# Third layer's cross attention: padded rotary queries, turning by transposes, and latents of two heads in one product

### What does this kernel compute?

```python
def _L2_xattn_ref(q, kv, seg_id, W_kvc, W_dq, W_uq, W_qr, W_uk, W_kr, W_uv, W_o):
    H, HD = (16, 128)
    KVC, QC, R = (128, 192, 64)
    LOOKBACK = 8
    kv_c = kv @ W_kvc
    q_c = q @ W_dq
    q_nope = (q_c @ W_uq).reshape(b, lq, H, HD).transpose(0, 2, 1, 3)
    q_rope = (q_c @ W_qr).reshape(b, lq, H, R).transpose(0, 2, 1, 3)
    k_nope = (kv_c @ W_uk).reshape(b, lk, H, HD)
    v = (kv_c @ W_uv).reshape(b, lk, H, HD)
    k_rope = kv_c @ W_kr
    q_rope, k_rope = _rope(q_rope, lq), _rope(k_rope, lk)
    scale = 1.0 / np.sqrt(HD + R).astype(np.float32)
    scores = (jnp.einsum('bhqd,bkhd->bhqk', q_nope, k_nope) + jnp.einsum('bhqr,bkr->bhqk', q_rope, k_rope)) * scale
    good = (k_ids <= qs) & (k_ids >= qs - LOOKBACK)
    scores = jnp.where(good[:, None, :, :], scores, NEG)
    attn = jax.nn.softmax(scores, axis=-1)
    out = jnp.einsum('bhqk,bkhd->bqhd', attn, v).reshape(b, lq, H * HD)
    return out @ W_o
```

### What was edited?

The rotary queries go into a tile of 128 rows per head, in which the other head's 64 rows are zero (cleared by GpSimd, filled by four VectorE copies instead of two ScalarE copies), and the rotary product has 128 rows. Scores, masking, maximum and exponentials are signalled head by head. ScalarE multiplies the exponentials by one over their sum; the scaled identity is gone, and the turning is a transpose. The latents of two heads are one product of 224 columns for each chunk. The head products and the output product are interleaved with the last two stages.

```diff
--- before.py
+++ after.py
@@ -1860,19 +1860,17 @@
     qcT = L.sb("qcT", [QP, QN, S])
     qr = place["qr"][:].rearrange("p (h b x) e -> p h b (x e)", h=H, b=2)
     qrot = place["qrot"][:, 0:H, :]
-    qrT = place["qrT"][:].rearrange("p j c t -> p (j c) t")
+    qrZ = L.sb("qrZ", [P, H // 2, 2, S])
     qaT, qnT = place["qaT"], place["qnT"]
     latT, oT = qaT, qnT
     sc = place["sc"][:, 0:4 * SC].rearrange("p (k t) -> p k t", k=4)
     mx, sums = L.sb("mx", [S, 4]), L.sb("sums", [S, 4])
-
-    shares = L.sb("shares", [S, 4, S])
     pT = L.sb("pT", [KC, 4, NKC, S])
-    s = L.sems("small_in var rstd xn xn_turned xnT queries qcT qr_done qr_rot qr_turned qrT qn qnT qa qaT scores scaled exps "
-               "shares p_turned pT lat latT heads oT y x_done stats dve_link")
+    s = L.sems("small_in var rstd xn xn_turned xnT queries qcT qr_done qr_rot zeroed qr_turned qr_in qn qnT qa qaT scores scaled exps "
+               "shares probs p_turned pT lat latT heads oT y x_done stats dve_link")
     bank = g.bank
     PAIR_BANKS = (6, 0, 2, 4)
-    QA_BANKS, OUT_BANKS, Y = (2, 3, 4, 5), (6, 7, 0, 1), bank[2]
+    QA_BANKS, OUT_BANKS, Y = (2, 3, 4, 5), (6, 7, 0, 3), bank[1]
 
     def first_bank(j):
         return PAIR_BANKS[j % 4]
@@ -1910,17 +1908,24 @@
             dve.tensor_tensor(x2, src[:, :, 0, :], sin, ALU.mult)
             link(dve.tensor_tensor(tmp, src[:, :, 1, :], cos, ALU.mult))
             dve.tensor_tensor(x2, x2, tmp, ALU.add).then_inc(s["qr_rot"], 1)
+        for n in range(2):
+            dve.wait_ge(s["qr_turned"], n + 1)
+            for b in range(2):
+                rows = slice(R * b, R * b + R)
+                ins = dve.tensor_copy(qrZ[rows, 4 * n:4 * n + 4, b, :],
+                                      bank[n][rows, 0:4 * S].rearrange("p (m t) -> p m t", m=4))
+            ins.then_inc(s["qr_in"], 1)
         for j in range(STAGES):
             first, ks = first_bank(j), slots(j)
-            dve.wait_ge(s["scores"], j + 1)
             for n in range(2):
-                ins = dve.scalar_tensor_tensor(sc[:, ks.start + n, :], bank[first + n][0:S, 0:SC], SCALE, fill[:], ALU.mult, ALU.add)
-            link(ins)
-            dve.tensor_reduce(mx[:, ks], sc[:, ks, :], AXX, ALU.max, negate=True).then_inc(s["scaled"], 1)
-            dve.wait_ge(s["exps"], j + 1)
-            link(dve.reciprocal(sums[:, ks], sums[:, ks]))
-            dve.tensor_tensor(shares[:, ks, :], g.ident[0:S, 0:S].unsqueeze(1).broadcast_to([S, 2, S]),
-                              sums[:, ks].unsqueeze(2).broadcast_to([S, 2, S]), ALU.mult).then_inc(s["shares"], 1)
+                at = ks.start + n
+                dve.wait_ge(s["scores"], 2 * j + n + 1)
+                link(dve.scalar_tensor_tensor(sc[:, at, :], bank[first + n][0:S, 0:SC], SCALE, fill[:], ALU.mult, ALU.add))
+                dve.tensor_reduce(mx[:, at:at + 1], sc[:, at, :], AXX, ALU.max, negate=True).then_inc(s["scaled"], 1)
+            for n in range(2):
+                at = ks.start + n
+                dve.wait_ge(s["exps"], 2 * j + n + 1)
+                dve.reciprocal(sums[:, at:at + 1], sums[:, at:at + 1]).then_inc(s["shares"], 1)
         dve.wait_ge(s["y"], 1)
         x = g.x[:, 0, :]
         dve.tensor_tensor(x, x, Y[0:S, :], ALU.add).then_inc(s["x_done"], 1)
@@ -1931,6 +1936,11 @@
     def gpsimd(pool):
         pool.wait_ge(s["var"], 1)
         inv_root(pool, g, g.rstd[:, :, 0], s["rstd"])
+        pool.wait_ge(s["rstd"], 1)
+        for b in range(2):
+            rows = slice(R * (1 - b), R * (1 - b) + R)
+            pool.memset(qrZ[rows, :, b, :], 0.0).then_inc(s["zeroed"], 1)
+            pool.wait_ge(s["zeroed"], b + 1)
 
         pool.wait_ge(g.factor_in[0], 16)
         for r in range(1, 8):
@@ -1970,55 +1980,74 @@
                 hd = 4 * n + k
                 ins = pe.matmul(bank[QA_BANKS[n]][:, k * S:(k + 1) * S], wukT[:, hd, :], qnT[:, hd, :], start=True, stop=True)
             ins.then_inc(s["qa"], 1)
-        for j in range(STAGES + 2):
...
-                pe.wait_ge(s["latT"], STAGES - 2)
+
+        def scores(j):
+
+            first = first_bank(j)
+            pe.wait_ge(s["qaT"], j // 2 + 1 if j < 2 else QUADS)
+            pe.wait_ge(s["qr_in"], 1 if j == 0 else 2)
+            if j == 0:
+                pe.wait_ge(s["zeroed"], 2)
+                pe.wait_ge(s["qnT"], QUADS)
+            if j >= 4:
+                pe.wait_ge(s["latT"], j - 3)
+            for n in range(2):
+                out = bank[first + n][0:S, 0:SC]
+                pe.matmul(out, qaT[:, 2 * j + n, :], kvT[:], start=True, stop=False)
+                pe.matmul(out, qrZ[:, j, n, :], krT[:], start=False, stop=True).then_inc(s["scores"], 1)
+
+        def turn(j):
+
+            for n in range(2):
+                pe.wait_ge(s["probs"], 2 * j + n + 1)
+                for k in range(NKC):
+                    ins = pe.transpose(bank[first_bank(j) + n][0:KC, k * S:(k + 1) * S],
+                                       sc[:, slots(j).start + n, k * KC:(k + 1) * KC], g.ident[0:S, 0:S])
+            ins.then_inc(s["p_turned"], 1)
+
+        def latents(j):
+
+            pe.wait_ge(s["pT"], j + 1)
+            for k in range(NKC):
+                ins = pe.matmul(bank[first_bank(j)][:, 0:2 * S].rearrange("p (h t) -> p h t", h=2), kv[:, k, :], pT[:, slots(j), k, :],
+                                start=k == 0, stop=k == NKC - 1)
+            ins.then_inc(s["lat"], 1)
+
+        def heads(n, latT_in):
+
+            pe.wait_ge(s["latT"], latT_in)
             for k in range(4):
                 hd = 4 * n + k
                 ins = pe.matmul(bank[OUT_BANKS[n]][:, k * S:(k + 1) * S], wuv[:, hd * HD:(hd + 1) * HD], latT[:, hd, :], start=True, stop=True)
             ins.then_inc(s["heads"], 1)
+
+        def output(n):
+
+            pe.wait_ge(s["oT"], n + 1)
+            for hd in range(4 * n, 4 * n + 4):
+                ins = pe.matmul(Y[0:S, :], oT[:, hd, :], wo[:, hd, :], start=hd == 0, stop=hd == H - 1)
+            return ins
+
+        for j in range(STAGES):
+            scores(j)
+            if j >= 1:
+                turn(j - 1)
+            if j >= 2:
+                latents(j - 2)
+
+        heads(0, STAGES - 3)
+        heads(1, STAGES - 3)
+        turn(STAGES - 1)
+        latents(STAGES - 2)
         pe.wait_ge(g.weight_in["l2x_wo"], g.weight_all["l2x_wo"])
-        for hd in range(H):
-            if hd % 4 == 0:
-                pe.wait_ge(s["oT"], hd // 4 + 1)
-            ins = pe.matmul(Y[0:S, :], oT[:, hd, :], wo[:, hd, :], start=hd == 0, stop=hd == H - 1)
-        ins.then_inc(s["y"], 1)
+        output(0)
+
+        heads(2, STAGES - 2)
+        latents(STAGES - 1)
+        output(1)
+        heads(3, STAGES)
+        output(2)
+        output(3).then_inc(s["y"], 1)
 
     def scalar(act):
         act.wait_ge(s["xn_turned"], 1)
@@ -2032,27 +2061,44 @@
 
         for n in range(QUADS):
             quad_out(qnT, 4 + n, n, "qn", "qnT")
-        for n in range(2):
-            quad_out(qrT, n, n, "qr_turned", "qrT")
         for n in range(QUADS):
             quad_out(qaT, QA_BANKS[n], n, "qa", "qaT")
-        for j in range(STAGES + 2):
...
-                         g.psum[0:KC, first:first + 2, 0:NKC * S]).then_inc(s["pT"], 1)
+
+        def exps(j):
+            for n in range(2):
+                at = slots(j).start + n
+                act.wait_ge(s["scaled"], 2 * j + n + 1)
+                act.activation(sc[:, at, :], sc[:, at, :], ACT.Exp, bias=mx[:, at:at + 1], accum_out=sums[:, at:at + 1]).then_inc(s["exps"], 1)
+
+        def normed(j):
+            for n in range(2):
+                at = slots(j).start + n
+                act.wait_ge(s["shares"], 2 * j + n + 1)
+                act.activation(sc[:, at, :], sc[:, at, :], ACT.Identity, scale=sums[:, at:at + 1]).then_inc(s["probs"], 1)
+
+        def turned(j):
+            act.wait_ge(s["p_turned"], j + 1)
+            act.copy(pT[:, slots(j)].rearrange("p h k t -> p h (k t)"),
+                     g.psum[0:KC, first_bank(j):first_bank(j) + 2, 0:NKC * S]).then_inc(s["pT"], 1)
+
+        def latents_out(j):
+            act.wait_ge(s["lat"], j + 1)
+            act.copy(latT[:, 2 * j:2 * j + 2, :].rearrange("p h t -> p (h t)"), bank[first_bank(j)][:, 0:2 * S]).then_inc(s["latT"], 1)
+
+        for j in range(STAGES):
+            exps(j)
+            normed(j)
+            if j >= 1:
+                turned(j - 1)
             if j >= 2:
-                act.wait_ge(s["lat"], j - 1)
-                act.copy(latT[:, 2 * j - 4:2 * j - 2, :].rearrange("p h t -> p (h t)"),
-                         bank[first_bank(j - 2)][:, 0:2 * S]).then_inc(s["latT"], 1)
-        for n in range(QUADS):
-            quad_out(oT, OUT_BANKS[n], n, "heads", "oT")
+                latents_out(j - 2)
+        quad_out(oT, OUT_BANKS[0], 0, "heads", "oT")
+        quad_out(oT, OUT_BANKS[1], 1, "heads", "oT")
+        turned(STAGES - 1)
+        latents_out(STAGES - 2)
```

(17 more changed lines are left out.)

### Where does the old version spend its time?

One profiled execution on the slowest core, in us unless ns is written; L12 is line 12 of the kernel. 1 busy time (PEld: TensorE's weight loads), 2 busy tenths in 40 slices (PEclk: granted clock), 3 DMA queues, 4 the chain that ended last, 5 costly groups with the idle time before them and its releaser, 6 DMA issues. The chain is left out here.

```text
span 630.3 us, 6995 instructions; the slowest of 8 cores (617.9 to 630.3 us)
## 1 busy us (share of the span) xinstructions
PE 530.0 (84%) x2610; PEld 320.9 (51%) x2610; DVE 352.6 (56%) x677; ACT 275.2 (44%) x429; POOL 114.3 (18%) x51
## 2 busy tenths in 40 slices
PE   1895996999989799796435897897999879999896
PEld 0362452444458456565223456474666349675652
DVE  5969999998626469983487157355440134230113
ACT  3718670678567338586776013032332013232110
POOL 0533005500000063063113000099100000000000
PEclk9998887999989887667556685895999899759998
DMA  8660000004014399103002999577700493900000
GB/s 241 233 198 37 4 1 1 6 2 135 1 35 151 102 338 340 54 10 116 28 1 72 283 237 348 165 253 259 194 0 1 151 339 147 345 4 0 1 0 15
DMA packets 12690, 76.39 MB, mean 121 GB/s; under 512 B 4369, under 2 KB 5129, under 8 KB 8016
## 3 DMA queue, kind: packets, MB, share of 16 engines
q1 hardware_dynamic: 12240, 75.83, 37.5%
q10 hardware_dynamic: 416, 0.12, 0.1%
HBM read 75.51 MB, written 0.43 MB: 120 GB/s over the span
## 5 line engine op out<-in xcount | busy, mean ns | idle before, releaser
L116 POOL TENSOR_TENSOR row_rstd<-row_rstd,const_mhalf 112x1 f32<-112x1 f32 x12 | 6.6, 549 | 353.4 <-DVE row_rstd L124 353.4
L790 PE MATMUL psum<-weights,l0f_ident 128*128 128x512 bf16 x225 | 55.8, 398 | 10.1 <-DVE weights L639 10.1
L639 DVE TENSOR_SCALAR weights<-weights 128x1024 bf16<-128x1024 bf16 (+1 forms) x115 | 46.8, 471 | 2.7 <-PE psum L790 2.2
L869 ACT ACTIVATE l0f_signs<-weights,l0f_threshold 128x1024 bf16<-128x1024 bf16 (+1 forms) x45 | 45.6, 1100 | 3.6 <-PE psum L783 3.6
L869 ACT ACTIVATE weights<-weights,l0f_threshold 128x1024 bf16<-128x1024 bf16 x40 | 42.5, 1148 | 3.0 <-POOL weights L584 3.0
L790 PEld LDWEIGHTS psum<-weights,l0f_ident 128*128 128x128 bf16 x225 | 22.6, 102 | 40.1 <-DVE weights L639 13.4
L584 POOL TENSOR_TENSOR weights<-weights,l0f_rscale 128x1024 bf16<-128x1024 bf16 (+1 forms) x16 | 33.6, 2121 | 31.6 <-DVE l0f_rscale L662 31.6
L783 PE MATMUL psum<-l0f_signs,l0f_half_step 128*128 128x512 bf16 x85 | 23.9, 425 | 13.3 <-ACT l0f_signs L869 13.3
L1938 POOL TENSOR_TENSOR weights<-weights 128x2048 f32<-128x2048 f32 x7 | 31.7, 4535 | 10.6 <-DMA weights<-in_l2f_factors 10.1
L579 ACT COPY weights<-psum 128x512 bf16<-128x512 bf16 x33 | 25.7, 853 | 10.4 <-PE psum L568 10.4
L1302 ACT ACTIVATE weights<-weights,round_bias,l1t_rmean 128x2048 f32<-128x2048 f32 x12 | 24.4, 2084 | 7.7 <-DVE l1t_rmean L1317 7.7
(11 more groups left out here) (485 smaller groups left out, 1098.3 us busy)
## 6 DMA issues: line engine op xcount, KB each, us to landing
weights<-in_l2f_factors SPq DMA_DIRECT2D x8, 1024.0 KB, 7.4
weights<-in_l1f_gate SPq DMA_DIRECT2D x1, 4096.0 KB, 18.3
weights<-in_l1f_up SPq DMA_DIRECT2D x1, 4096.0 KB, 30.1
weights<-in_l1f_down SPq DMA_DIRECT2D x1, 4096.0 KB, 25.2
weights<-in_l2x_wo SPq DMA_DIRECT2D x1, 4096.0 KB, 30.1
weights<-in_l3a_wo SPq DMA_DIRECT2D x1, 4096.0 KB, 20.6
weights<-in_l0a_w SPq DMA_DIRECT2D x1, 3104.0 KB, 17.7
weights<-in_l2a_w SPq DMA_DIRECT2D x1, 3072.0 KB, 12.7
```

What stands on the lines that cost most here:

```text
L639: dve.tensor_scalar(step[made % SLOTS][:, 0:width_of(q)].rearrange("p (k e) -> p k e", e=BLOCK), raw_blocks[:, blocks_of(q), :], least[k], ...
L790: ins = pe.matmul(code_sum[q % 2][:, c:c + 512], ident16[:], step[made % SLOTS][:, c:c + 512], start=False, stop=last)
L869: act.activation(sign[made % SIGN_SLOTS][:, 0:width_of(q)], raw_blocks[:, blocks_of(q), :].rearrange("p k e -> p (k e)"), ACT.Sign, bias=t ...
```

### How long did it take before?

| What | before |
|---|---|
| time, median of 3 (lowest to highest) | 635.59 us (631.59 to 638.73) |
| span of the profiled execution, slowest core (core 7) | 630.3 us |
| spans of the eight cores | 617.9 to 630.3 us |
| cores 0 to 7 | 622.8, 617.9, 630.3, 626.3, 623.2, 621.5, 625.4, 630.3 us |
| mean granted TensorE clock, cores 0 to 7 | 0.896, 0.903, 0.855, 0.860, 0.866, 0.871, 0.861, 0.853 |
| busy, share of the span (core 7) | PE 84%, DVE 56%, ACT 44%, POOL 18% |
| first to last scores product on core 7 | 420.0 to 469.6 us |
| granted clock on cores 0, 1, 3, 4, 6 from 428 to 436 us | 1.00, 0.87, 1.00, 1.00, 1.00 |
| granted clock on cores 2, 5, 7 from 428 to 436 us | 0.54, 0.50, 0.51 |

### Did it help?

The kernel now needs 1.7% less time.

| | before | after |
|---|---|---|
| time, median of 20 | 632.38 us | 625.39 us |
| ratio after/before, 95% interval | | 0.9834 (0.9810 to 0.9857) |
| span of the profiled execution, slowest core | 630.3 us | 619.5 us |
| spans of the cores | 617.9 to 630.3 us | 611.5 to 619.5 us |

The kernel became 1.7% faster, about 10.5 us (0.0166 x 632.4). This ratio compares the undisturbed executions alone (eleven of the twenty of the changed kernel: of the other nine, three had a die at a lower granted clock, and six took 632 to 633 us for a reason that no trace here shows), while the medians hold all twenty and differ by 7.0 us or 1.1%, and three of the experiments had too few undisturbed executions for a ratio and are judged by the stretches in their traces.

The account below looks back on a forecast made before the run. TensorE was taken to set the pace; start 10, last five stages 4.3 and tail 1 gave about 15 us on this core, some 8 on clock-keeping cores, one ending last: 635.6 - 11 = 624.6, predicted 624.5, range 616 to 632.

Parts of the forecast that it names:

- TensorE sets the pace in a steady stage: Steady stage at full clock: TensorE busy 5.90 of 5.90 us, ScalarE 2.14, VectorE 2.50; about 5.05 us after the change.
- ScalarE's two more passes stay off the path: Each stage: ScalarE gets two more passes, about 1.2 us, and stays under 3.5 us, off the path.
- transposes and a double-wide latent product save 0.85 us a stage: Steady stage: transposes take 0.65 us off the turning, double-width latent products perhaps 0.2 less; about 5.05 us remain.
- the padded rotary product costs the same: Scores of each stage: the padded rotary product streams the same columns, so no change in time was expected.
- the wait before the first turning and its lower clock disappear: First stages: neither the 3.19 us wait nor the lower clock; 16 us of work takes about 6, 10 us less.
- the scores would start at the same time: Ahead of the first scores: the forecast counted no loss; only its way to a slower kernel had scores 8 to 10 us later.
- The rival: Start: four VectorE query copies held at 2.8 us or more each, scores 8 to 10 us later, about 642 us; slower 0.05.
- the tail would save 1 us and get a new wait of 2 us before the head products: Reordered tail: fills one wait, gets a new one of about 2 us before the first head products; about 1 us less.

### Why was the prediction right in its total and wrong in three of its terms?

The forecast of 624.5 us (about 11 us less) met the measured 625.39 us. That the two times agree so closely is partly luck, as the forecast was counted from 635.6 us, a median of three, where twenty executions have 632.38; what agrees is the ratio, 0.983 as forecast and 0.9834 (0.9810 to 0.9857) as measured. The main cause of the gain is the shorter work from the first scores to the output added: 52.5 us on every core, where the kernel before took 67.1 us on the cores that kept their clock and up to 76.7 us on the others, 71.3 in the mean. Nearly half of that is given back ahead of the scores, where the stretch from the normalization grew from 22.5 to 31.5 us in the mean. 18.8 less 9.0 is 9.9 us, by the unrounded means. The forecast had a smaller gain after the scores' start (by about 7 us: 15 against 22.6 on core 7, 8 against 14.6 on the cores that kept their clock) and no loss ahead of it. The two errors nearly cancelled, so that the total came out right by luck.

- **That TensorE sets the pace in a steady stage, and that ScalarE's two more passes stay off the path: right.** TensorE is busy 4.32 of 4.32 us, ScalarE 3.25.
- **That transposes and a double-wide latent product save 0.85 us a stage: right.** With products in place of the transposes the same stretch took 57.4 us instead of 52.5; the turning takes 0.64 us a stage instead of 1.30, the latents 1.15 instead of 1.34.
- **That the padded rotary product costs the same: wrong, the mis-sized term of the stage.** I counted streamed columns, and both kinds stream 375. But a score product took up to 0.81 us from start to start when products of 64 and of 128 rows alternate, and 0.63 us when all have 128. With 64 rows put back alone, the stage went from 4.32 to 5.06 us and the stretch from 52.5 to 57.9. The stage thus fell by 1.58 us, not by 0.85. So the row count is the cause. How it acts is read from the rows and was not tested by itself: in the kernel before, the weight load of a rotary product began with the product (424.00 and 424.01 us) and took 0.17 us, about what each product lost, and in the changed kernel it begins 0.31 us ahead. In the Trainium skill, "TensorE: Matmul & The Clock Gate", Part 3, a weight load is said to overlap with products in flight only when the row group differs. Here the load overlapped where all products had the same 128 rows, and did not at a switch between 128 and 64 rows, so for these float32 products the measurement decides against it.
- **That the wait before the first turning and its lower clock disappear: right.** On core 7 the granted clock is 1.00 from 434.1 to 439.3 us, in the first stages; before it was 0.51 and 0.56 there, after a wait of 3.19 us. It was worth about 8 to 10 us on four of the eight cores (75.0 to 76.7 against 67.1 us), and nothing on the others. One of the four, core 1, I had counted among those that kept their clock, by its 0.87 from 428 to 436 us; it had 0.50 from 423.2 to 430.0 and 0.51 from 440.3 to 443.7 us.
- **That the scores would start at the same time: wrong, the step that failed.** I had put the clearing of the padded tile into GpSimd's idle time and did not ask what VectorE did then. It was normalizing the rows: 1.15 us instead of 0.55. TensorE waited 1.5 us instead of 0.91, and on core 7 its granted clock then was 0.57 for 8 us, where it had stayed at 1.00; it fell so on all eight cores. The rotation of the queries came later and met GpSimd's adds; its four instructions with two SBUF inputs took up to 4.7 us each instead of 0.43, and TensorE stood 2.2 to 8.4 us. The clearing added alone to the kernel before lengthened the start from 22.5 to 32.5 us and the time by a factor of 1.0119 (1.0069 to 1.0168). With the adds held until the rotation was done, the start took 22.8 us on seven cores; with the clearing moved away as well, 19.1 us on all eight. So of the mean 31.5 us, 19.1 are the work itself, 3.7 the clearing with its clock and 8.7 the collision. The kernel before had 19.1 and 3.4 us of collision. The collision also depends on when the factors land: with only the clearing moved, three cores that kept their clock up to the rotation still started late (25.0 to 28.7 us). The Trainium skill, "SBUF — State Buffer", "SBUF: two separate sides", says that VectorE and GpSimd arbitrate for a shared pair of ports, which the loser waits for, and that a VectorE instruction with two SBUF inputs needs it against a GpSimd one that reads SBUF. The rotation's rows agree: those with one input in PSUM took 0.41 to 0.42 us amid the adds, those with two in SBUF up to 4.7.
- **The rival, that the four new copies of the queries would be held by the adds at 2.8 us or more each: right in the later start, wrong in its instruction.** All four together took 2.54 us amid the adds. But the adds did hold up the rotation before them, and the scores did start about 9 us later in the mean. The time of 642 us did not come, since the stages gave back more than that.
- **That the tail would save 1 us and get a new wait of 2 us before the head products: wrong.** I read the semaphore's count as one stage too many. The head products follow the latents with no gap, and the tail, from the turning behind the last scores to the output added, is 3.5 us shorter (22.2 instead of 25.7 us).

What stays open: why the clock fell after a wait of 1.5 us on all eight cores of the changed kernel, but on only seven when the adds were held back; what the ratio of the kernel with both causes moved away is, which its runs (0.973 to 1.011) leave unsettled; and why the kernel with products in place of the transposes measured 1.0045 (0.996 to 1.013), though its two stretches together took 90.3 us in the mean of the six cores that show no long low clock, against 93.9 us before.

### What carries over to other kernels?

Before an instruction is put into an engine's idle time, look at what every other engine does in that same microsecond: here 1.9 us of clearing on idle GpSimd moved the scores by 9 us, through a normalization that it slowed by 0.6, a lower clock, and adds that the next VectorE work then met. Products of different row counts in turn can be slower than all of them padded with zeros to 128 rows, so compare their start-to-start times and not their columns. When the total comes out as forecast, still check the stretches: two errors, of some 7 and 9 us, had nearly cancelled.

### What did the runs show of the hardware?

- Alternating products of 64 and 128 rows, float32, 375 columns: up to 0.81 us from start to start, the first weight load beginning with its product; all on 128 rows: 0.63 us, the load beginning 0.31 us ahead.
- VectorE's normalization (112x512 float32 within SBUF, two scalars per row) took 1.15 us with a GpSimd clearing of 64x896 float32 beside it and 0.55 us without, on every core.
- VectorE's 112x256 sum or difference of two SBUF operands took 0.43 us, and 3.8 to 4.7 us for most of those that met GpSimd's adds of 128x2048; a product with one input in PSUM (0.41 to 0.42 us), a masking of PSUM (0.55 us) and a reduction (0.54 us) kept their times.
- A wait of TensorE of 1.5 us for the normalization was followed by a lower granted clock on all eight cores of the changed kernel, and on seven of eight with the adds held back; one of 0.91 us was not on any core of the kernel before, nor was one of 0.98 us on any core with both causes moved away.
- Six float32 transposes of 112x125 blocks took 0.64 us to the next group of products, six products with the identity 1.30 us.
